# Output sums and state on TensorE, router on raw rows, normaliser in column 33, routing in five groups

## What was changed

- The carried-in part, scaled by VectorE, is added in PSUM by a matmul with the identity; ScalarE copies the sum out.
- The state is accumulated in PSUM, head by head: the new sum, and the old state times a diagonal matrix of the decay, built by ScalarE (32 matrices, 16 for each half of the chunks). ScalarE copies the state out.
- The normaliser goes, scaled, into column 33 of each head; the squares and their sum then take 33 columns instead of 32.
- The router takes raw rows: its weights are centred once, its logits are scaled by 1/std within the exponential. Transposes and copies go by unit.
- Rows are chosen and placed in five groups of 4, 4, 4, 3 and 1 chunks; scatters are issued chunk by chunk.
- Every engine's order changes; the weight slots go from 16 to 15, and stores of the base rows move behind the loop but for three.

```diff
-    NW = 11
-    NSLOT = 16
-    LAG = 5
-    CHOSEN = LAG + CH + 1
+    NW = 10
+    NSLOT = 15
+    GROUPS = [(0, CH), (CH, 2 * CH), (2 * CH, 3 * CH), (3 * CH, NT - 1), (NT - 1, NT)]
+    GOT = [q for q, (a, z) in enumerate(GROUPS) for _ in range(a, z)]
...
         carried = sb("carried", [P, NH, H1])
         hs = sb("hs", [P, 4, NH, H1])
-        sq = sb("sq", [P, 2, NH, HD])
+        sq = sb("sq", [P, 2, NH, H1])
         qm = sb("qm", [P, 2, G, HG, P])
         xt = sb("xt", [P, 2, D])
         xtT = sb("xtT", [P, 2, G, P])
         base = sb("base", [P, 2, D])
         state = sb("state", [P, 2, G, HG * H1])
-        fresh = sb("fresh", [P, G * HG * H1])
+        dg = sb("dg", [P, 2 * B * G, P])
         tok = sb("tok", [P, 2, CH, P])
         chdec = sb("chdec", [P, B * G, 2])
         small = sb("small", [P, 6, 2, NH])
...
+            def scatter_rows(n):
+                q = GOT[n]
+                pool.wait_ge(slot_ready, q + 1)
+                pool.wait_ge(gate_ready, q + 1)
+                pool.wait_ge(rstd_ready, unit_of(n) + 1)
...
+                if s % 2 == 0 and s >= 4:
+                    row_scale((s - 4) // 2)
+                if s >= 10:
+                    scatter_rows(s - 10)
                 if s % 2 == 0 and s >= 2:
                     head_scale((s - 2) // 2)
-                if s % 2 == 1 and s >= 3:
-                    row_scale((s - 3) // 2)
-            for u in (PAIRS, PAIRS + 1):
-                head_scale(u)
-            for u in (PAIRS, PAIRS + 1):
+            head_scale(PAIRS)
+            head_scale(PAIRS + 1)
+            scatter_rows(6)
+            scatter_rows(7)
+            scatter_rows(8)
+            scatter_rows(9)
+            for u in range(PAIRS - 1, PAIRS + 2):
                 row_scale(u)
-            scatter_rows(B - 2)
-            scatter_rows(B - 1)
+            for n in range(10, NT):
+                scatter_rows(n)
...
+            def diagonals(f):
+                act.wait_ge(chdec_ready, f + 1)
+                for i in range(f * HB * G, (f + 1) * HB * G):
+                    for k in range(2):
+                        last = nc.scalar.activation(dg[:, 2 * i + k, :], ident, ACT.Copy, scale=chdec[:, i, k:k + 1])
+                last.then_inc(dg_ready, 1)
+            def copy_state(n):
+                k = n_state(n)
+                act.wait_ge(state_done, k)
+                if k > 2:
+                    act.wait_ge(early_done, k - 2)
+                nc.scalar.copy(state[:, k % 2].rearrange("p g w -> p (g w)"),
+                               pstate[:, 0:G * HG * H1]).then_inc(state_ready, 1)
+            def copy_outputs(n):
+                act.wait_ge(own_done, n + 1)
+                if n >= 4:
+                    act.wait_ge(norm_step, n // 2 - 1)
+                nc.scalar.copy(hs[:, n % 4].rearrange("p h d -> p (h d)"), own).then_inc(hs_ready, 1)
...
-            def norm_x1(n):
...
+                act.wait_ge(rstd_ready, unit_of(z - 1) + 1)
+                for n in range(a, z):
+                    last = nc.scalar.activation(lwork[:, q % 2, 1, n - a], lwork[:, q % 2, 0, n - a], ACT.Exp,
+                                                scale=rowsX[:, n, D + 1:D + 2])
...
             decay_of(0)
+            diagonals(0)
+            values(2)
+            copy_state(0)
+            decay_of(1)
             softplus_exp(1)
             for s in range(NT):
-                if s + 1 < NT:
-                    decay_of(s + 1)
+                if s % 2 == 1 and s >= 5:
+                    copy_x1((s - 5) // 2)
+                if s % 2 == 0 and s >= 6:
+                    copy_logits((s - 6) // 2)
+                if s == 4:
+                    copy_tok(1)
+                copy_outputs(s)
+                if s % 2 == 0 and s >= 2:
+                    squares((s - 2) // 2)
+                if s + 1 < NT and (s + 1) % CH < CH - 1:
+                    copy_state(s + 1)
+                if s + 2 < NT:
+                    decay_of(s + 2)
                 if s == 0:
                     softplus_ln(1)
-                if s == 3:
+                if s == 2:
                     exp_args(1)
-                if s == 4:
-                    copy_tok(1)
-                if s + 2 < NT:
-                    values(s + 2)
-                if s >= LAG:
-                    norm_x1(s - LAG)
-                if s >= LAG + 1:
-                    copy_logits(s - LAG - 1)
-                if s >= CHOSEN and (s - CHOSEN) % CH == 0:
-                    exp_logits((s - CHOSEN) // CH)
-                if s >= LAG:
-                    copy_x1(s - LAG)
-                if s % 2 == 0 and s >= 2:
-                    squares((s - 2) // 2)
-                if s == NT - 1:
+                if s == 5:
+                    diagonals(1)
+                if s + 3 < NT:
+                    values(s + 3)
+                if s in (8, 12):
+                    exp_logits((s - 8) // CH)
+                if s >= 9:
...
+            def centre_router():
+                pe.wait_ge(par_in2, 16 * (1 + 2 * B))
+                for g in range(G):
+                    last = nc.tensor.matmul(pstate[:, 0:CW], tri_f[:, P:2 * P], wr[:, g, :], start=(g == 0),
+                                            stop=(g == G - 1))
+                last.then_inc(wc_done, 1)
...
+                    nc.tensor.matmul(own, ident, carried[:].rearrange("p h d -> p (h d)"), start=True, stop=False)
                 for h in range(NH):
                     for t in range(HG):
                         lo = h * P + t * HD
                         last = nc.tensor.matmul(pown[t * HD:(t + 1) * HD, h * H1:(h + 1) * H1],
                                                 decay[:, n % 5, lo:lo + HD],
-                                                ve[:, n % 4, h * H1:(h + 1) * H1], start=True, stop=True)
+                                                ve[:, n % 4, h * H1:(h + 1) * H1], start=not more,
+                                                stop=not more or h == NH - 1)
...
+                for h in range(NH):
+                    g, t = divmod(h, HG)
+                    o_ = pstate[t * HD:(t + 1) * HD, h * H1:(h + 1) * H1]
+                    last = nc.tensor.matmul(o_, ctxN[:, n, h * HD:(h + 1) * HD], vp[:, k % 2, h, :],
+                                            start=True, stop=(c == 0))
+                    if c > 0:
+                        last = nc.tensor.matmul(o_, dg[:, 2 * (b * G + g) + c - 1, t * HD:(t + 1) * HD],
+                                                state[:, (k - 1) % 2, g, t * H1:(t + 1) * H1],
+                                                start=False, stop=True)
...
+                        last = nc.tensor.transpose(xtT_ps(u)[:, o:o + P], rowsX[:, n, g * P:(g + 1) * P], ident)
...
+            state_sum(0)
+            scores(1)
             for s in range(NT):
-                if s >= 1:
-                    scores(s)
-                if s % CH < CH - 1:
-                    state_sum(s)
-                if s >= LAG + 1:
-                    if s > CHOSEN:
-                        pe.wait_ge(cnt_read, (s - CHOSEN - 1) // CH + 1)
-                    router(s - LAG - 1)
-                if s >= 1:
-                    outputs(s - 1)
-                if s >= LAG:
-                    if s > LAG:
-                        pe.wait_ge(log_ready, s - LAG)
-                    transpose_x1(s - LAG)
+                own_outputs(s)
+                if s + 1 < NT:
+                    if (s + 1) % CH < CH - 1:
+                        state_sum(s + 1)
+                    early_outputs(s + 1)
+                if s + 2 < NT:
+                    scores(s + 2)
+                if s % 2 == 1 and s >= 5:
+                    router((s - 5) // 2)
+                if s in (9, 13):
+                    counts((s - 9) // CH)
                 if s == 3:
                     token_gates(1)
                 if s == 4:
                     state_decays(1)
-                if s >= CHOSEN and (s - CHOSEN) % CH == 0:
-                    pe.wait_ge(xtT_ready, s - LAG + 1)
-                    counts((s - CHOSEN) // CH)
-            n = NT - LAG
-            pe.wait_ge(cnt_read, B - 2)
-            router(n - 1)
-            outputs(NT - 1)
-            pe.wait_ge(log_ready, n)
-            transpose_x1(n)
-            router(n)
-            pe.wait_ge(c_ready, NT)
-            transpose_x1(n + 1)
-            transpose_x1(n + 2)
-            router(n + 1)
-            router(n + 2)
-            transpose_x1(n + 3)
-            router(n + 3)
-            pe.wait_ge(log_ready, n + 1)
-            counts(B - 2)
-            transpose_x1(n + 4)
-            router(n + 4)
-            pe.wait_ge(cnt_read, B - 1)
-            counts(B - 1)
+                if s % 2 == 0 and s >= 4:
+                    transpose_x1((s - 4) // 2)
+            transpose_x1(PAIRS - 1)
+            transpose_x1(PAIRS)
+            router(PAIRS - 1)
+            counts(2)
+            router(PAIRS)
```

(201 more changed lines are left out.)

254 lines of the change are left out of this document (103 added, 151 removed).

## The program it belongs to

```python
# 1: mLSTM attention, for each batch and head, q = layernorm(x), k = v = ctx
cs = concatenate([0, cumsum(log_sigmoid(fg))])
log_D = where(lower_triangle, cs[1:, None] - cs[None, 1:], -inf) + ig.T
m = max(log_D, axis=-1, keepdims=True)
C = (q @ k.T / sqrt(32)) * exp(log_D - m)
h = C / (max(abs(C.sum(-1)), exp(-m)) + 1e-6) @ v
x = x + h * rsqrt(mean(h * h) + 1e-6)
# 2: top-1 mixture of experts
xt = layernorm(x); logits = xt @ w_router
top1 = argmax(logits); gate = softmax(logits)[top1]
pos = how many earlier rows chose the same expert    # accepted if pos < 80
y = (silu(xt_e @ w_gate[e]) * (xt_e @ w_up[e])) @ w_down[e]
out = x + xt + where(accepted, gate * y, 0)
```

## Baseline

| what | value |
|---|---|
| median of three runs | 259.91 us (259.54 to 260.4) |
| profiled execution's own time | 259.07 us |
| its span in the trace | 257.3 us |
| busy, PE (TensorE matmul) | 197.8 us, 77% |
| busy, DVE (VectorE) | 171.2 us, 67% |
| busy, POOL (GpSimd) | 126.0 us, 49% |
| busy, ACT (ScalarE) | 105.6 us, 41% |
| DMA | 52.46 MB, mean 204 GB/s |

### Its profile

One profiled execution on the slowest core, in us unless ns is written; L12 is line 12 of the kernel. 1 busy time (PEld: TensorE's weight loads), 2 busy tenths in 40 slices (PEclk: granted clock), 3 DMA queues, 4 the chain that ended last, 5 costly groups with the idle time before them and its releaser, 6 DMA issues.

```text
span 257.3 us, 7564 instructions
## 1 busy us (share of the span) xinstructions
PE 197.8 (77%) x2868; PEld 155.2 (60%) x2868; DVE 171.2 (67%) x496; ACT 105.6 (41%) x285; POOL 126.0 (49%) x129
## 2 busy tenths in 40 slices
PE   0999785861977595588487284989999999999990
PEld 0899762531645373455255163978888888888860
DVE  3675756599988897999989976025655556455540
ACT  1236558955484979394954344201010110101100
POOL 7131006125253628362468826633666766667652
PEclk9999999795699997999889755799999999999996
DMA  7970069779978898432282894477999999610010
GB/s 202 329 221 24 0 188 359 246 230 310 267 250 276 271 295 267 137 96 73 58 276 103 264 382 175 140 169 191 308 349 329 366 296 390 185 37 26 25 30 18
DMA packets 37732, 52.46 MB, mean 204 GB/s; under 512 B 6435, under 2 KB 22314, under 8 KB 37696
## 3 DMA queue, kind: packets, MB, share of 16 engines
q1 hardware_dynamic: 35392, 47.86, 59.7%
q0 software_dynamic: 2304, 4.12, 4.8%
HBM read 40.92 MB, written 9.58 MB: 196 GB/s over the span
## 4 chain that ended last, share of the span: by engine, by line
PE 47%; DVE 22%; DMA 9%; issue 5%; SPq 5%; POOL 5%; ACT 5%; POOLq 1%; DVEq 0%; ACTq 0%
PE pq L861 16%; PE pq L870 12%; DMA decay<-mrows 7%; PE pown L654 4%; POOL small L433 3%; PE pstate L879 3%; PE pq L710 2%; SPq L307 2%; DVE decay L1046 2%; PE pq L695 2%; ACT decay L539 2%; DVE st L1143 2%; DMA rowsX<-in_x_dram 2%; DVE rowsX L1139 1%; DVE hs L1135 1%
## 5 line engine op out<-in xcount | busy, mean ns | idle before, releaser
L472 POOL DMA_INDIRECT out_dram<-qkT x32 | 29.2, 912 | 28.5 <-DVE qkT L1287 27.6
L409 POOL TENSOR_SCALAR_AFFINE_SELECT decay<-decay 128x1024 f32<-128x1024 f32 x16 | 18.3, 1141 | 46.7 <-DMA decay<-mrows 46.5
L641 ACT ACTIVATE qkT<-pq 128x160 f32<-128x160 f32 x32 | 9.7, 304 | 75.6 <-PE pq L861 71.3
L539 ACT ACTIVATE decay<-decay,tok 128x128 f32<-128x128 f32 x128 | 39.0, 387 | 1.6 <-POOL decay L409 1.6
L710 PE MATMUL pq<-qm,qkT 128*128 128x512 f32 x64 | 36.2, 695 | 1.1 <-DMA qm<-qkT 1.1
L433 POOL TENSOR_TENSOR small<-small,cst 128x16 f32<-128x16 f32 (+1 forms) x9 | 24.3, 2701 | 15.1 <-DVE small L1084 15.0
L861 PE MATMUL pq<-qkT,W 128*64 128x80 f32 x704 | 29.3, 236 | 0.0
L1278 DVE TENSOR_TENSOR qkT<-pq,qkT 128x160 f32<-128x160 f32 x32 | 10.4, 325 | 25.0 <-ACT qkT L641 25.0
L861 PEld LDWEIGHTS pq<-qkT,W 128*64 128x64 f32 x704 | 25.8, 138 | 1.8
L464 POOL TENSOR_TENSOR qkT<-qkT 80x256 f32<-80x256 f32 x32 | 23.7, 740 | 5.9 <-DVE qkT L1264 5.4
L870 PE MATMUL pq<-W,qkT 128*80 128x256 f32 x88 | 24.0, 395 | 0.0
(11 more groups left out here) (154 smaller groups left out, 414.1 us busy)
## 6 DMA issues: line engine op xcount, KB each, us to landing
decay<-mrows SPq DMA_DIRECT2D x16, 512.0 KB, 5.9
W<-in_L_ffn_w_gate_dram SPq DMA_DIRECT2D x22, 256.0 KB, 3.6
W<-in_L_ffn_w_up_dram SPq DMA_DIRECT2D x22, 256.0 KB, 4.2
W<-in_L_ffn_w_down_dram SPq DMA_DIRECT2D x22, 256.0 KB, 5.4
xbuf<-xinit SPq DMA_DIRECT2D x1, 2600.0 KB, 12.7
qkT<-xbuf SPq DMA_DIRECT2D x7, 325.0 KB, 6.5
qm<-qkT SPq DMA_DIRECT2D x64, 32.0 KB, 3.8
out_dram<-base SPq DMA_DIRECT2D x16, 128.0 KB, 3.5
```

What stands on the lines that cost most here:

```text
L409: nc.gpsimd.affine_select(out=v, in_=v, compare_op=ALU.is_ge, fill=NEG, base=0, pattern=[[0, NH], [1, P]], channel_multiplier=-1).then_inc ...
L472: nc.gpsimd.indirect_dma_start(out=out_rows, out_offset=bass.IndirectOffsetOnAxis(ap=erow[0:C, d % NR, D + 3:D + 4].bitcast(U32), axis=0), ...
L539: last = nc.scalar.activation(v, v, ACT.Exp, bias=tok[:, f, c, r0 + h:r0 + h + 1])
```

## Measured

New time over old: 1.0466, so slower.

| | before | after |
|---|---|---|
| median of four runs | 259.73 us (259.32 to 260.4) | 271.46 us (270.96 to 273.74) |
| ratio, 95% interval | 1 | 1.0466 (1.0403 to 1.053) |
| profiled execution, its span | 259.07 us, 257.3 us | 271.41 us, 269.6 us |
| DVE busy | 171.2 us, 67% | 151.5 us, 56% |

The change made the kernel slower by 4.7%, though VectorE has 20 us less to do. A ratio compares the undisturbed runs of each side, so it isn't quite the ratio of two medians.

A forecast was written before the change was run, and what follows sets the result against it. VectorE was taken to pace the later loop (busy 20.71 of 22 us), with transfers also holding the early loop. 259.9 - 9 + 2 (diagonals) + 2 (tail) = about 255 us; predicted 254.5 us, range 245 to 262.

The forecast's parts named there:

- VectorE loses 9.6 us of busy work, so 9 us of gain: Loop, 84 to 150 us: additions, mask, state updates, normaliser step leave VectorE, 9.6 us busy; 9 us counted as gain.
- 16 diagonals, about 6 us on ScalarE, 2 us of it in the sum: Before the second chunk's decay, ScalarE builds 16 matrices at up to 0.387 us, about 6 us; transfer waits leave 2 us.
- 2 us for the tail, and what follows stays as it is: Last rows chosen and placed in two groups behind statistics: 2 us more; warm-up of 6.55 us and TensorE-bound experts unchanged.
- The way to slower that I named, 263 us: Diagonals delay second half's running maximum and transfers 6 us, tail grows 2 us, only 5 us of saving arrives; slower: 0.21.

## Looking back

### Why the prediction was wrong

I forecast 254.5 us, with 245 to 262 us as the range; the kernel took 271.46 us. The main cause of the loss is the new order of the queues, which made three waits that the old order didn't have. With all three taken out the kernel took 260.97 us, 1.0057 of the time before (0.9998 to 1.0116), against 1.0466 with them. In the traces the span grew by 12.3 us: 6.4 in one step of the loop, 2.5 in the steps behind it, 1.1 in the steps ahead of it, 1.1 in the tail and 1.8 in the experts, less 0.6 in the head stage.

**The largest single wait was not in the sum at all.** Scores moved two chunks ahead on TensorE, in front of a matmul of 0.38 us that makes the second half's decays. The scores waited for their queries; VectorE waited 7.44 us for the small matmul, ahead of its sixth decay product. The step between the fifth and sixth products took 11.1 us instead of 4.8. With that matmul put ahead of the scores, and VectorE's copy moved to the end of its step, it took 5.7 us, and the kernel 268.17 us.

**"VectorE loses 9.6 us of busy work, so 9 us of gain": the step of the prediction that failed.** VectorE did lose work: from the sixth to the last decay product its busy time fell from 57.8 to 44.7 us, more than forecast. But that stretch took 67.4 us, against 64.9 before. A busy share of 94%, read in one window of 22 us, had been taken as a pace that falls with the work. The new order put VectorE's scaling of the carried-in part between two products, and behind TensorE's own sum of the same step: 22.1 us of waits took the place of the work. With the carried-in matmuls put first and two buffers these waits nearly went (17.0 to 0.3 us in the later loop), yet that stretch took 63.1 us, 1.8 us less than before the change, and not 9: waits for GpSimd and ScalarE rose from 4.4 to 15.1 us. Halving GpSimd's power gained 1.1% in the old kernel and no more than that with the three waits taken out, and copying the values ahead of the exponentials gained nothing clear, so neither is the one limit. What paces that stretch was not found.

A warning stood in the trace before: for a part of this stretch the chain of work that ended last did not run through VectorE, but through a transfer of a decay row, GpSimd's mask and its power:

```profile
89.94 6.68 DMA decay<-mrows
96.76 1.09 POOL decay L409
97.85 3.05 POOL small L433
```

**"16 diagonals, about 6 us on ScalarE, 2 us of it in the sum": a miscount, and a size that came near by luck.** The kernel builds 16 matrices in all, not the 32 of the change's description, and 8 of them, not 16, ahead of the second chunk's decay. They took 2.4 us, and they are on the chain that ended last:

```profile
41.07 1.79 ACT dg L560 x7
...
43.02 0.38 ACT dg L560
```

The second product started 7.1 us after the first instead of 3.8 us; besides the diagonals it stood behind VectorE's gate work, which waited for a ScalarE step (L505) that the new order puts behind the second chunk's exponentials. At the fifth product only 1.1 us of it was left.

**"2 us for the tail, and what follows stays as it is": near the size for the stretch, and the wrong reason.** From the last product to the experts the tail took 34.7 us, 1.1 us more. The later slots were not what held it: base stores, moved behind the loop, with two buffers in turn, held the queue that asks for the experts' rows until 178.0 us, 5.5 us behind the last scatter. With base rows 8 to 15 in rows of their own the stretch took 31.0 us and the kernel 267.63 us. The experts didn't stay as they were either: TensorE had idled 4.0 us after its warm-up, its granted clock was 0.50 of 2.4 GHz, that is 1.2 GHz, at the first expert, and they took 87.3 instead of 85.5 us; with the early row loads the warm-up ran up to them, the clock was 1.00, and they took 85.5 us.

**The way to slower that I named, 263 us,** had the diagonals delaying the running maximum and its transfers. The store of that maximum was issued 1.3 us later (62.30 against 60.97 us); the delay there was small, and the loss came from the queues' order.

### What to carry to other kernels

A busy share near 100% bounds the time from below only; work taken off such an engine is gained only as far as no queue's order puts a wait in its place, so follow each new neighbour in a queue to what it waits for. A small operation that others need must not stand behind a large one that waits for a transfer. When stores move to the end, look at what stands behind them in the same queue, and tie a warm-up to the last thing the work waits for.

### What the runs showed of the hardware

A VectorE multiplication of 128x512 (`hs` by the power's result) took 0.69 us at most in the kernel before, and up to 1.58 us after. In the timeline of the kernel after:

```profile
95.74 1.09 POOL L416 TENSOR_SCALAR_AFFINE_SELECT decay<-decay 128x1024 f32<-128x1024 f32 x1
95.81 1.56 DVE L1172 TENSOR_TENSOR hs<-hs,small 128x512 f32<-128x512 f32 x1 [0.69 <-POOL small L442]
```

The end of GpSimd's power releases both GpSimd's next mask and VectorE's multiplication; the mask starts 0.07 us earlier, and the multiplication ends 0.54 us behind the mask's end, a little less than its own 0.69 us. Of the seven such multiplications after the change three overlap a mask and took 1.56, 1.03 and 1.58 us; four overlap none and took 0.68 or 0.69. In the kernel before, a mask that started 0.12 us behind an addition of the same shape took 1.53 us instead of 1.09, and the addition 0.69. The Trainium skill, page "SBUF — State Buffer", section "SBUF: two separate sides", says that VectorE operations with two SBUF inputs and GpSimd operations that read SBUF hold a shared pair of ports for a whole instruction and the later one blocks. The trace agrees: 1.56 us here against 0.69 us where no mask runs.
